# Causal self-attention: the groups that find the row maxima are split anew, diagonal blocks together and keys ahead of them apart

**Profile.** The page is one execution under the profiler, slowest core; times in us unless marked ns, Lnnn a source line. Parts: engine busy times, 40 slices in busy tenths (PEclk is TensorE's granted clock), DMA queues, the critical chain, the costliest instruction groups (busy, mean ns, idle before and its releaser), DMA issues. The chain is left out here.

```text
span 1419.9 us, 27146 instructions
## 1 busy us (share of the span) xinstructions
PE 1302.7 (92%) x10821; PEld 798.2 (56%) x10823; DVE 894.0 (63%) x2232; ACT 719.5 (51%) x1572; POOL 173.7 (12%) x223
## 2 busy tenths in 40 slices
PE   5799898889999989998899899999889999998998
PEld 5445464556544555455544554556337777776776
DVE  4668476754578666776577747864654777775343
ACT  1468433222258655775478446854343666664121
POOL 1203110200003220322023201321000000000000
PEclk9999799999999999999999999999996999999999
DMA  3200000200000000000000000001103000000000
GB/s 121 80 11 3 1 1 1 89 22 0 1 23 3 2 21 1 24 2 1 21 24 3 1 22 24 3 1 48 62 0 122 1 1 1 1 1 1 1 1 15
DMA packets 5452, 26.98 MB, mean 19 GB/s; under 512 B 656, under 2 KB 3024, under 8 KB 4560
## 3 DMA queue, kind: packets, MB, share of 16 engines
q1 hardware_dynamic: 5328, 25.26, 4.9%
HBM read 24.73 MB, written 0.52 MB: 18 GB/s over the span
## 5 line engine op out<-in xcount | busy, mean ns | idle before, releaser
L1037 DVE TENSOR_REDUCE minus_max<-ps 128x2 f16<-128x1024 f32 (+2 forms) x320 | 252.5, 826 | 70.9 <-PE ps L1027 70.6
L1461 ACT ACTIVATE scratch<-ps 128x512 f32<-128x512 f32 (+1 forms) x480 | 232.1, 536 | 67.8 <-PE ps L1356 61.8
L1435 POOL TENSOR_SCALAR_AFFINE_SELECT scratch<-scratch 128x512 f32<-128x512 f32 x160 | 100.5, 640 | 561.1 <-ACT scratch L1461 561.1
L1356 PE MATMUL ps<-stacks 32*128 32x512 f16 (+3 forms) x640 | 143.3, 304 | 0.0
L1720 PEld LDWEIGHTS ps<-weights,hidden 128*128 128x128 f32 x1088 | 127.0, 192 | 16.7 <-issue 16.7
L1370 PE MATMUL ps<-scratch,stacks 128*32 128x256 f32 (+2 forms) x1600 | 127.9, 400 | 5.3 <-DVE hidden L1293 5.3
L1720 PE MATMUL ps<-weights,hidden 128*128 128x128 f32 x1088 | 127.1, 275 | 0.0
L1021 PE MATMUL ps<-stacks 32*128 32x128 f16 (+3 forms) x640 | 98.5, 305 | 5.0 <-DVE scratch L1182 4.1
L1356 PEld LDWEIGHTS ps<-stacks 32*128 32x128 f16 x640 | 45.0, 92 | 101.9 <-ACT scratch L1461 48.7
L1799 DVE TENSOR_TENSOR hidden<-hidden,ps 128x512 f32<-128x512 f32 x72 | 49.3, 687 | 79.4 <-ACT hidden L1766 79.1
L1027 PEld LDWEIGHTS ps<-row_masks 32*128 32x128 bf16 x2560 | 90.1, 93 | 16.0
(11 more groups left out here) (322 smaller groups left out, 2369.4 us busy)
## 6 DMA issues: line engine op xcount, KB each, us to landing
weights<-in_l3f SPq DMA_DIRECT2D x1, 4184.0 KB, 13.3
weights<-in_l1f SPq DMA_DIRECT2D x1, 3076.0 KB, 10.4
weights<-in_l2b SPq DMA_DIRECT2D x4, 768.5 KB, 4.2
weights<-in_l2a SPq DMA_DIRECT2D x4, 707.5 KB, 4.1
weights<-in_l0f SPq DMA_DIRECT2D x1, 2756.0 KB, 9.1
weights<-in_l3x SPq DMA_DIRECT2D x1, 2126.0 KB, 7.8
weights<-in_l0x SPq DMA_DIRECT2D x1, 2114.0 KB, 10.7
weights<-in_l2f SPq DMA_DIRECT2D x1, 1616.5 KB, 7.0
```

Of the source, the lines that this page charges most:

```text
L1037: return core.nc.vector.tensor_reduce(core.minus_max[:, u % 2, i, first:first + HROWS + 1:HROWS], banks[:, :, 0:(i + 1) * P], AX.X, ALU.ma ...
L1356: last = nc.tensor.matmul(ring_bank(place_of_tile(n))[:, col:col + w], core.k_stack[head_rows(j), c, b * S + kt * P:b * S + (kt + 1) * P], ...
L1435: nc.gpsimd.affine_select(diagonal, diagonal, pattern=[[0, HPC], [1, P]], compare_op=ALU.is_ge, fill=0.0, base=0, channel_multiplier=-1).t ...
L1461: nc.scalar.activation(core.head_probs[:, (u % 2) * HPC + k % HPC, at:at + w], ring_bank(place_of_tile(n))[:, 0:w], ACT.Exp, scale=float(H ...
```

**Starting point.**

| | before |
|---|---|
| median of 3 runs (lowest to highest) | 1421.69 us (1420.35 to 1422.61) |
| the profiled execution, its own time | 1421.64 us |
| its span in the profile | 1419.9 us |
| TensorE products, busy | 1302.7 us, 92% |
| VectorE busy | 894.0 us, 63% |
| ScalarE busy | 719.5 us, 51% |
| GpSimd busy | 173.7 us, 12% |
| mask products (L1027) | 2560, 97.7 us busy |
| row products (L1021) | 640, 98.5 us busy |
| reductions to maxima (L1037) | 320, 252.5 us busy, mean 826 ns |
| exponentials (L1461) | 480, 232.1 us busy, mean 536 ns |

**Computes.**

```python
hd = d // H                                   # d 128, H 16
q = (x @ wq).reshape(b, s, H, hd)             # b 2, s 512
k = (x @ wk).reshape(b, s, H, hd)
v = (x @ wv).reshape(b, s, H, hd)
scores = jnp.einsum('bqhd,bkhd->bhqk', q, k) / np.sqrt(hd).astype(np.float32)
causal = jnp.tril(jnp.ones((s, s), bool))
scores = jnp.where(causal, scores, jnp.finfo(scores.dtype).min)
attn = jax.nn.softmax(scores, axis=-1)
o = jnp.einsum('bhqk,bkhd->bqhd', attn, v).reshape(b, s, d)
...
```

**Change tried.** The eight groups of a unit are divided otherwise. For each pair of heads one group (DIAGONAL) holds the four diagonal blocks, 128 queries against their own 128 keys, side by side in a bank for each head, and its mask is added with eight products whose right side repeats the mask over the four blocks. The other three groups of a pair hold the keys ahead of the diagonal block for query tiles 1, 2 and 3 (128, 256 and 384 keys) and have no mask. A row's maximum now comes from two reductions, put together by a minimum over the negated values (whole_maxima), once a unit. In the loop of later units the row products stand ahead of the score tile that they followed, and the mask of a diagonal group is split in two halves behind score tiles. The first four score tiles are taken in the order of heads 2, 0, 1, 3. The diff, cut to its core (PARTS_BEHIND leaves the values where they were):

```diff
 UNITS = B * NC
 GROUPS = 2 * NTB
-TILE_ORDER = (0, 3, 2, 1)
-GROUP_PAIRS = (1, 0, 1, 1, 0, 1, 0, 0)
-GROUP_TILES = tuple(TILE_ORDER[GROUP_PAIRS[:g].count(GROUP_PAIRS[g])] for g in range(GROUPS))
+GROUP_PAIRS = (1, 0, 0, 1, 0, 1, 0, 1)
+GROUP_TILES = (0, 3, 0, 3, 1, 2, 2, 1)
+MASK_BLOCKS = tuple(range(P // HROWS))
+DIAGONAL = 3
 
 
 def head_rows(j):
@@ -1010,32 +1011,55 @@
     return slice(HROWS * j, HROWS * (j + 1))
 
 
-def row_scores(core, u, g, banks):
-
-
+def row_products(core, u, g, banks):
 
     nc = core.nc
-    b, c, pair, i = u // NC, u % NC, GROUP_PAIRS[g], GROUP_TILES[g]
-    for k in range(2):
-        j = 2 * pair + k
-        nc.tensor.matmul(banks[:, k, 0:(i + 1) * P], core.q_stack[head_rows(j), c, b * S + i * P:b * S + (i + 1) * P],
-                         core.k_stack[head_rows(j), c, b * S:b * S + (i + 1) * P], start=True, stop=False,
-                         tile_position=(HROWS * j, 0))
-    for r in range(P // HROWS):
+    b, c, pair, w = u // NC, u % NC, GROUP_PAIRS[g], GROUP_TILES[g]
+    blocks = [(i, i * P, (i + 1) * P, i * P) for i in range(NTB)] if w == DIAGONAL else [(w + 1, 0, (w + 1) * P, 0)]
+    for i, lo, hi, at in blocks:
         for k in range(2):
             j = 2 * pair + k
-            last = nc.tensor.matmul(banks[:, k, i * P + HROWS * r:(i + 1) * P], core.row_masks[head_rows(j), 0, r, :],
-                                    core.row_masks[head_rows(j), 1, r, HROWS * r:P], start=False,
-                                    stop=(r == P // HROWS - 1), tile_position=(HROWS * j, 0))
+            last = nc.tensor.matmul(banks[:, k, at:at + hi - lo], core.q_stack[head_rows(j), c, b * S + i * P:b * S + (i + 1) * P],
+                                    core.k_stack[head_rows(j), c, b * S + lo:b * S + hi], start=(at == 0),
+                                    stop=(w != DIAGONAL), tile_position=(HROWS * j, 0), skip_group_check=True)
     return last
 
 
+def row_mask(core, g, banks, blocks=MASK_BLOCKS):
+
+    nc = core.nc
+    pair = GROUP_PAIRS[g]
+    for r in blocks:
+        for k in range(2):
+            j = 2 * pair + k
+            upper = core.row_masks[head_rows(j), 1, r, HROWS * r:P]
+            last = nc.tensor.matmul(banks[:, k, :].rearrange("p (i n) -> p i n", n=P)[:, :, HROWS * r:P],
+                                    core.row_masks[head_rows(j), 0, r, :],
+                                    upper.unsqueeze(1).to_broadcast([HROWS, NTB, P - HROWS * r]), start=False,
+                                    stop=(r == MASK_BLOCKS[-1]), tile_position=(HROWS * j, 0), skip_group_check=True)
+    return last
+
+
+def row_scores(core, u, g, banks):
+    last = row_products(core, u, g, banks)
+    return row_mask(core, g, banks) if GROUP_TILES[g] == DIAGONAL else last
+
+
 def row_maxima(core, u, g, banks):
 
-    pair, i = GROUP_PAIRS[g], GROUP_TILES[g]
+    pair, w = GROUP_PAIRS[g], GROUP_TILES[g]
     first = ONE_ROW + 2 * pair * HROWS
-    return core.nc.vector.tensor_reduce(core.minus_max[:, u % 2, i, first:first + HROWS + 1:HROWS],
-                                        banks[:, :, 0:(i + 1) * P], AX.X, ALU.max, negate=True)
+    if w == DIAGONAL:
+        return core.nc.vector.tensor_reduce(core.minus_max[:, u % 2, :, first:first + HROWS + 1:HROWS].rearrange("p i k -> p k i"),
+                                            banks.rearrange("p k (i n) -> p k i n", n=P), AX.X, ALU.max, negate=True)
+    return core.nc.vector.tensor_reduce(core.ahead_max[:, u % 2, w, 2 * pair:2 * pair + 2],
+                                        banks[:, :, 0:(w + 1) * P], AX.X, ALU.max, negate=True)
+
+
+def whole_maxima(core, u):
+
+    place = core.minus_max[:, u % 2, 1:NTB, ONE_ROW:P:HROWS]
+    return core.nc.vector.tensor_tensor(place, place, core.ahead_max[:, u % 2, :, :], ALU.min)
...
+            dve.wait_ge(*max_ready.at(GROUPS))
+            whole_maxima(core, 0).then_inc(*maxima_whole.up(1))
...
+    HEADS = (2, 0, 1, 3, 0, 1, 2, 3, 0, 1, 2, 3)
...
-            def maxima(u, g):
+            def rows(u, g):
...
-                row_scores(core, u, g, row_banks(n)).then_inc(*rows_ready.up(1))
+                last = row_products(core, u, g, row_banks(n))
+                if GROUP_TILES[g] != DIAGONAL:
+                    last.then_inc(*rows_ready.up(1))
+
+            def mask(u, g, blocks=MASK_BLOCKS):
+                if GROUP_TILES[g] != DIAGONAL:
+                    return
+                last = row_mask(core, g, row_banks(group(u, g)), blocks)
+                if blocks[-1] == MASK_BLOCKS[-1]:
+                    last.then_inc(*rows_ready.up(1))
+
+            def maxima(u, g):
+                rows(u, g)
+                mask(u, g)
...
             def turn_maxima(u):
-                pe.wait_ge(*max_ready.at(GROUPS * u))
+                pe.wait_ge(*maxima_whole.at(u))
...
+            FIRST_HALF, SECOND_HALF = MASK_BLOCKS[:2], MASK_BLOCKS[2:]
             for u in range(UNITS + 1):
                 for quarter in range(QUARTERS):
                     groups, folded = early(u, quarter), u == UNITS - 1 and fold is not None
+                    two_first = u > 0 and bool(groups) and quarter == 2
                     if u < UNITS:
-                        scores(u, 3 * quarter)
-                        if groups:
+                        if u == 0:
+                            scores(u, 3 * quarter)
                             maxima(*groups[0])
+                        elif groups:
+                            rows(*groups[0])
+                        if u > 0:
+                            scores(u, 3 * quarter)
+                        if two_first:
+                            mask(*groups[0], FIRST_HALF)
+                            scores(u, 3 * quarter + 1)
+                            mask(*groups[0], SECOND_HALF)
+                        elif groups and u > 0:
+                            mask(*groups[0])
                         if quarter == 3 and u + 1 < UNITS:
                             turn_maxima(u + 1)
-                    if u >= 1 and quarter < 2:
-                        values(u - 1, 1 + 2 * quarter)
+                    if u >= 1:
+                        for part in PARTS_BEHIND.get((quarter, 0), ()):
+                            values(u - 1, part)
                     if u < UNITS:
-                        scores(u, 3 * quarter + 1)
+                        if u == 0:
+                            scores(u, 3 * quarter + 1)
+                            maxima(*groups[1])
+                        elif groups:
+                            rows(*groups[1])
+                        if u > 0 and not two_first:
+                            scores(u, 3 * quarter + 1)
+                            if groups:
+                                mask(*groups[1], FIRST_HALF)
...
-                    if u < UNITS:
-                        if len(groups) == 2:
-                            maxima(*groups[1])
                         if folded and quarter == 2:
                             fold.fold_keys(pe)
                         scores(u, 3 * quarter + 2)
+                        if groups and u > 0:
+                            mask(*groups[1], MASK_BLOCKS if two_first else SECOND_HALF)
...
+                    if groups and quarter == 2:
+                        dve.wait_ge(*max_ready.at(GROUPS * (u + 1)))
+                        whole_maxima(core, u + 1).then_inc(*maxima_whole.up(1))
```

More of the change, by code:

```diff
@@ L1054, in project_heads @@
     LENT = {2 * NC + 3: 4, 3 * NC + 2: 7}
-    with core.stage("project_heads", 12) as (block, (product, parts_ready, whole_ready, high_ready, low_ready, stacked, out_by_scalar,
-                                  out_by_vector, v_ready, v_out, rows_ready, max_ready, *_)):
+    with core.stage("project_heads", 13) as (block, (product, parts_ready, whole_ready, high_ready, low_ready, stacked, out_by_scalar,
+                                  out_by_vector, v_ready, v_out, rows_ready, max_ready, maxima_whole, *_)):
         def row_banks(g):
@@ L1076, in emptied @@
                 engine.wait_ge(*out_by_scalar.at(sum(not by_vector(m) for m in range(n + 1))))
-        heads = Heads(emptied, product, v_out, max_ready)
+        heads = Heads(emptied, product, v_out, max_ready, maxima_whole)
         @block.tensor
@@ L1208, in _, with __init__ @@
                         evacuate(dve, n)
+            dve.wait_ge(*max_ready.at(GROUPS))
+            whole_maxima(core, 0).then_inc(*maxima_whole.up(1))
     return heads
 class Heads:
-    def __init__(self, emptied, product, v_out, max_ready):
-        self.emptied, self.product, self.v_out, self.max_ready = emptied, product, v_out, max_ready
+    def __init__(self, emptied, product, v_out, max_ready, whole_ready):
+        self.emptied, self.product, self.v_out, self.max_ready, self.whole_ready = emptied, product, v_out, max_ready, whole_ready
     def unit_in(self, engine, u):
@@ L1225, in values_in, with first_whole_in @@
         engine.wait_ge(*self.v_out.at(B))
+    def first_whole_in(self, engine):
```

(20 more changed lines are left out.)

**Estimate beforehand.** TensorE's instruction order was taken to bound self-attention; of 0.8 us saved a unit half was counted, 0.4 us over 35 units, 14 us in all, giving 1408 us with a range of 1394 to 1420.

**Effect.** The edit cost 1.6% of the run time.

The kernel of the change takes 1444.17 us, median of 4 runs (1441.07 to 1447.81), against 1421.02 us for the kernel before (4 runs, 1420.04 to 1422.61). The ratio is 1.0163, with a 95% interval from 1.014 to 1.0186: slower by 1.6%, where a gain was forecast. The profiled execution is the slowest of the four, 1447.81 us, with a span of 1445.8 us.

A forecast was written before the change was run, and what follows sets the result against it.

The forecast's parts named there:

- TensorE sets the pace of a unit: Inside self-attention TensorE's instruction order sets the pace: busy 8.86 us of a 9.00 us window, a unit taking 7.9 us.
- the price of the old masks: In self-attention, a group's eight small mask products hold TensorE for 0.24 us; eight groups make 1.9 us a unit.
- The price of the new masks: Two groups a unit carry masks, 1280 columns per head at 0.22 us for 512: 0.55 us each, 1.1 us together.
- the balance that was put at 0.8 us saved: TensorE saves about 0.8 us a unit, as masks cost 1.1 us in place of 1.9 us.
- a mask hides beside a score product on other strips: In self-attention units, TensorE saves a little more than 0.8 us where a mask hides beside a score product on other rows.
- The slack of ScalarE and VectorE: Inside self-attention ScalarE and VectorE each have about 17% of slack, and TensorE none.
- the halving of the gain: Of 0.8 us saved a unit half arrives, 0.4 us, as ScalarE and VectorE are almost full and banks hand on waits.
- 7.1 us: A unit's time with the whole saving, at which ScalarE and VectorE, each near 6.6 us of work, would be almost full.
- The way to a loss that the forecast named: Later units: rows first, split masks delay VectorE's large reduction, TensorE waits; 0.4 us a unit gives 1436 us; slower: chance 0.10.
- The first unit's groups: The groups beside the projections wait for VectorE and give nothing.

**Why the prediction was wrong.**

The main cause: the change moves the masks of eight groups, where they lay in short pieces beside other work, into two steps a unit in which they are the longest thing on TensorE. These two steps take 0.87 us each where 0.30 and 0.63 us stood. The masks cost 0.52 us a unit before and 1.07 us after, measured by leaving them out of either kernel. Each head's products run on their own 32 rows of the array, four such strips side by side. A step, which is what TensorE runs between two products that use the whole array, ends when the busiest strip is through. In the steps of this table its length follows the columns of that strip, 0.22 us for each 512 and about 0.11 us on top:

| step, and the columns on its busiest strip | by the rule | measured |
|---|---|---|
| before: row product 128, mask 320: 448 | 0.30 us | 0.30 us |
| after, no mask: score tile 512 | 0.33 us | 0.32 us |
| before: row product 512, mask 320: 832 | 0.47 us | 0.47 us |
| before: row product 384, mask 320, score tile 512: 1216 | 0.63 us | 0.63 us |
| after: four diagonal blocks 512, mask 1280: 1792 | 0.88 us | 0.87 us |
| after with score tiles moved onto those strips: 2304 | 1.10 us | 1.09 us |

In the two steps of the change that hold masks, one pair of strips has 1792 columns while the other pair has 256 or 512. The last line shows best that strips decide: altering only which heads the first four score tiles take, with not one product more, cost 12 us (1456.38 us against 1444.17). The table leaves out steps in which TensorE waits for another engine, and one step of the kernel before that the rule misses:

```profile
898.55 0.33 PE L1356 MATMUL ps<-stacks 32*128 32x384 f16 x1
...
898.68 0.33 PE L1356 MATMUL ps<-stacks 32*128 32x384 f16 x2
...
899.00 0.64 PE L1370 MATMUL ps<-scratch,stacks 128*32 128x256 f32 x8
```

Its busiest strip has 576 columns, 0.36 us by the rule, and it took 0.45 us. Its second score tile, with the whole mask ahead of it in program order, started 0.13 us after the first. With the new order and the old groups both start together and the step takes 0.35 us (904.30 to 904.65); the unit gained nothing, as 0.12 us more passed before the next step, where TensorE then waited for a reduction.

The Trainium skill says in TensorEngine Tiling (Array Packing), Key Properties, that different tiles of the array can load weights and multiply in parallel; the trace agrees, with score and row products on different strips starting 0.01 us apart.

Point by point:

- That TensorE sets the pace of a unit was right: the steps' gains and losses came through, and they add up to the 0.47 us by which the unit grew from 7.88 to 8.35 us.
- The step that failed was the price of the old masks. The forecast read 0.24 us from the first mask product to the next full-array product and took it eight times, 1.9 us a unit. With all masks left out of the kernel before, a unit fell from 7.88 to 7.36 us: they cost 0.52 us, a quarter of that. Three things were overlooked. Of the 0.24 us, about 0.11 us stand before a full-array product with or without masks (a step whose busiest strip has 512 columns, 0.22 us, takes 0.32 us), so leaving a mask out of a step saved 0.15 us. Second, in some groups the mask shared the step with a score tile on other strips. Third, in the last two steps of a unit, which hold three of its eight groups, leaving the masks out gained nothing (1.15 and 0.49 us without them, 1.09 and 0.48 with them): without masks TensorE waits there for VectorE's reductions.
- The price of the new masks, 1280 columns in each of two groups, was right: 1.1 us a unit was forecast, and leaving them out of the changed kernel took a unit from 8.35 to 7.28 us, 1.07 us. So the balance that was put at 0.8 us saved is 1.07 less 0.52, 0.55 us lost; another 0.08 us came back elsewhere in the unit (7.36 against 7.28 us without masks).
- By its two prices, 0.24 us for a mask of 320 columns a strip and 0.55 us for one of 1280, the forecast had small products cost more than their columns. They do not: 64 mask products became 16, and a strip had the same 1280 columns of mask in each unit before and after. Eight products of 128 to 32 columns on two strips, 320 columns a strip, cost 0.15 us, and 320 columns at 0.22 us for 512 are 0.14 us. The Trainium skill, in TensorEngine Tiling (Array Packing), Instruction Overhead, gives each matmul an overhead of about 60 cycles, so that one column takes as long as 60. As an estimate from that figure, of the four sizes only the product of 32 columns would be billed for more than it has, by 28 columns or 0.01 us, which is too little for these runs to show.
- That a mask hides beside a score product on other strips is true of some steps and did not help: the score tiles are over long before 1792 columns are.
- The slack of ScalarE and VectorE, put at 17%, and the halving of the gain for it did not come into play, since nothing was gained. Without masks both kernels ran a unit in about 7.3 us, so 7.1 us was not far off; whether half of a gain would have been lost on the way stays open.
- The way to a loss that the forecast named, order and late reductions, was not the one taken: with the new order alone the kernel took 1420.7 us, ratio 0.9996 (0.9987 to 1.0006), and with the new groups in the old order 1444.8 us.
- The first unit's groups, put at nothing, lost: 1.0 us more stands between self-attentions (94.96 us where 93.96 stood). There, too, a diagonal group stands before a full-array product, at 877.96 with 0.87 us to the next one at 878.83 (before 0.30 us, 859.20 to 859.50). Without masks 0.48 us of the 1.0 us remain (93.87 us in the changed kernel, 93.39 in the other), so about half is the masks'. With masks and without, TensorE in the changed kernel then waits 0.8 us for VectorE's minimum before it joins the maxima; how much of the other half is that wait was not measured.

**What to carry to other kernels.**

Where products of 32 rows run side by side, price a step by the columns of its busiest strip, not by the count or the busy time of its instructions, and check that nothing on that strip starts late; gathering short pieces into one long one saves only if the long one still lies beside something as long on the other strips. Before a cost is taken off, find out how much of it lies on the path: the time from an instruction to the next contains what would pass without it, and in steps that end with a wait for another engine it can be worth nothing. Leaving the suspected work out of the kernel before, once, gives its whole worth (here 24 us for masks that were busy 97.7 us), which bounds what a cheaper form of that work alone can save.

**What the runs showed of the hardware.**

With the new groups in the old order TensorE started a score tile on strips without work (907.09) ahead of six mask products on the other strips (907.29) that precede it in program order. So products on different strips need not start in program order. Over a unit the order mattered little: 7.91 against 7.88 us with the order alone changed. In every step of the table above, from 448 to 2304 columns, 0.10 to 0.11 us are left beyond the columns of the busiest strip. In the step at 918.38 they lie at its end: the masks begin at 918.61, their 1280 columns take 0.55 us, and the full-array product starts at 919.25. The Trainium skill, in TensorEngine Tiling (Array Packing), Key Properties, says that changing the tiling mode drains TensorE; the 0.10 to 0.11 us agree with that, though no run here took the change of mode away.
